# Scores two pairs of heads ahead, and four expert slots moved from the tail into the attention of a batch

**Profile.** How to read it: one execution, slowest core, us unless ns; L and a number is a source line. 1 busy time by engine, 2 the same in 40 slices (tenths; PEclk the granted TensorE clock), 3 DMA queues, 4 the chain that set the end, 5 groups by cost and what they waited for, 6 DMA issues and landing times. The chain is left out here.

```text
span 2584.6 us, 37494 instructions
## 1 busy us (share of the span) xinstructions
PE 1975.7 (76%) x11408; PEld 1418.8 (55%) x11408; DVE 1404.7 (54%) x3538; ACT 1073.8 (42%) x2164; POOL 936.5 (36%) x1307
## 2 busy tenths in 40 slices
PE   5878787768888888878788887878788887567710
PEld 3555555545656565756566565746566565455610
DVE  3655656564656565664656565674746565423322
ACT  3344434433545454535445353535445353223300
POOL 2114232232231313152433425162433525234467
PEclk9888787878999999979989898989989898889965
DMA  4011111021313131242323232142323232355533
GB/s 181 1 33 42 33 34 45 21 80 44 102 44 101 42 98 51 61 142 70 115 71 117 66 105 80 56 146 73 117 66 121 68 96 84 113 158 176 181 116 115
DMA packets 172240, 223.86 MB, mean 87 GB/s; under 512 B 21872, under 2 KB 151552, under 8 KB 170512
## 3 DMA queue, kind: packets, MB, share of 16 engines
q1 hardware_dynamic: 147472, 154.33, 19.1%
q0 software_dynamic: 24576, 67.14, 8.1%
HBM read 129.03 MB, written 100.75 MB: 89 GB/s over the span
## 5 line engine op out<-in xcount | busy, mean ns | idle before, releaser
L916 ACT ACTIVATE probs<-ps_t 128x512 f32<-128x512 f32 (+1 forms) x768 | 397.7, 527 | 673.7 <-PE ps_t L547 670.6
L532 PE MATMUL ps_s<-KT,QT 128*128 128x256 f32 (+2 forms) x1024 | 361.8, 397 | 123.5 <-DVE mmax L1152 85.9
L547 PE MATMUL ps_t<-QT,KT 128*128 128x256 f32 (+2 forms) x1024 | 392.0, 430 | 53.5 <-DVE QT L1172 41.8
L1656 POOL DMA_INDIRECT sorted_x<-h_tok,place_u x256 | 255.0, 996 | 454.5 <-DVE place_u L1431 381.0
L597 PE MATMUL ps_m<-w_exp,hT 128*128 x1280 | 323.4, 397 | 58.2 <-ACT hT L906 45.5
L1152 DVE TENSOR_REDUCE mmax<-ps_s 128x1 f32<-128x512 f32 (+1 forms) x512 | 311.8, 618 | 89.6 <-PE ps_s L535 87.8
L532 PEld LDWEIGHTS ps_s<-KT,QT 128*128 128x128 f32 x1024 | 214.5, 220 | 197.5 <-DVE mmax L1152 111.4
L597 PEld LDWEIGHTS ps_m<-w_exp,hT 128*128 128x128 f32 x1280 | 238.6, 197 | 106.0 <-issue 78.3
L1672 POOL DMA_INDIRECT yg<-sorted_y,row_y x256 | 247.1, 965 | 92.7 <-issue 61.2
L1633 POOL TENSOR_SCALAR_AFFINE_SELECT probs<-probs 128x384 f32<-128x384 f32 x256 | 135.1, 528 | 401.2 <-ACT probs L916 399.6
L1641 POOL TENSOR_TENSOR work<-work 128x512 f32<-128x512 f32 x64 | 87.0, 1360 | 528.7 <-DVE work L1294 528.7
(11 more groups left out here) (174 smaller groups left out, 3011.4 us busy)
## 6 DMA issues: line engine op xcount, KB each, us to landing
xs<-sorted_x SPq DMA_DIRECT2D x320, 128.0 KB, 2.1
sorted_y<-ye SPq DMA_DIRECT2D x160, 256.0 KB, 2.1
x_in<-x SPq DMA_DIRECT2D x16, 512.0 KB, 4.5
x<-x SPq DMA_DIRECT2D x16, 512.0 KB
x_dram<-x SPq DMA_DIRECT2D x16, 512.0 KB, 5.4
sorted_x<-zeros SPq DMA_DIRECT2D x64, 128.0 KB
xc<-x_dram SPq DMA_DIRECT2D x64, 128.0 KB, 2.3
y<-xc SPq DMA_DIRECT2D x64, 128.0 KB, 1.7
```

What stands on the lines that cost most here:

```text
L532: mm(bank[:, at:at + n], QT[:, p, qt * P:(qt + 1) * P], KT[:, h, 0:n], start=True, stop=False, skip_group_check=True)
L547: ins = mm(bank[:, at:at + SEQ - q0], KT[:, h, kt * P:(kt + 1) * P], QT[:, p, q0:SEQ], start=True, stop=True)
L916: nc.scalar.activation(probs[:, h % PROB_BUFS, at:at + n], ps_t[:, f % 2, 0:n], ACT.Exp, scale=SCALE)\
L1656: po.indirect_dma_start(out=sorted_x[k % 2][:, :], out_offset=bass.IndirectOffsetOnAxis(ap=place_u[:, t, j:j + 1], axis=0), in_=h2_tok[:, ...
```

**Starting point.**

| what | value |
|---|---|
| time, median of 3 runs | 2586.53 us (2585.99 to 2586.64) |
| profiled execution: its own time, its span | 2586.29 us, 2584.6 us |
| TensorE (PE) busy | 1975.7 us, 76% |
| VectorE (DVE) busy | 1404.7 us, 54% |
| ScalarE (ACT) busy | 1073.8 us, 42% |
| GpSimd (POOL) busy | 936.5 us, 36% |
| one row maximum, 512 scores or fewer (L1152); two at once (L1149) | 618 ns; 690 ns |
| the maxima's return into QT (L1172) | 692 ns |

**Task.**

```python
h = layernorm(x) * (1 + ca) + sa
x = x + ga * attention(h)            # 16 heads of 16, causal, rotary Q and K, softmax
h = layernorm(x) * (1 + cb) + sb
combine = route(h)                   # 16 experts in 4 groups, 4 per token
for e in range(16):
    y_e = (silu(h @ w_gate[e].T) * (h @ w_up[e].T)) @ w_down[e].T
    out = out + combine[:, e:e+1] * y_e
x = x + gb * out
```

**Modification.** The scores of pair p+2, not p+1, are filled while the transposed scores of pair p are computed; the transposes of the maxima of pair p+1 come early in pair p. `s_at(p, k)` gives the place of a fill in the new order. The scores of pair 1 move to the end of the tail of the batch before. Pairs 6 and 7, which now have no scores beside them, take two slots each, pairs 1 and 3 one each; the tail keeps four (in the first batch of a part, pairs 6 and 7 take two, pair 5 one, and the tail five). The transposes of x for the next batch go into the last pair, `qkv(b+1, 0)` ahead of the last values, and its rotation to the front of the tail. In a slot's second half the transposes of the next tokens come before the down product.

```diff
+TAIL_ORDER = (5, 1, 3, 7, 0, 4, 2, 6)
+IN_TAIL = 4
-PAIR_ORDER = (6, 2, 4, 7, 5, 3, 1, 0)
-FIRST_PAIR_ORDER = (6, 7, 5)
+PAIR_ORDER = (6, 7, 6, 7, 3, 1, 5, 4, 2, 0)
+FIRST_PAIR_ORDER = (6, 7, 6, 7, 5)
...
+def s_at(p, k):
+
+    first = 0 if p == 0 else S_FILLS * p - 1
+    if k == S_FILLS - 1:
+        return s_at(p + 1, 0) + 1 if p + 1 < PAIRS else PAIRS * S_FILLS - 1
+    return first + k + (1 if p and k else 0)
...
             def slot_b(q):
+                if not last_duo(q):
+                    x_transposes(q + 1)
                 if not first_duo(q):
                     down(q - 1)
-                if not last_duo(q):
-                    x_transposes(q + 1)
...
             def attention(b):
                 for p in range(PAIRS):
...
                     fill_t(b, h0, 0)
-                    if more:
-                        fill_s(b, p + 1, 1)
-                    if slot is not None:
-                        slot_a(slot)
+                    if ahead:
+                        fill_s(b, p + 2, 0)
+                    if slots:
+                        slot_a(slots[0])
                     fill_t(b, h0, 1)
-                    if more:
-                        fill_s(b, p + 1, 2)
+                    if p + 1 < PAIRS:
+                        fill_s(b, p + 1, 6)
+                    if len(slots) == 2:
+                        slot_b(slots[0])
+                    if ahead:
+                        fill_s(b, p + 2, 1)
                     fill_t(b, h0, 2)
...
+                    if p + 1 == PAIRS and b < LAST:
+                        pe.wait_ge(s_used.sem, s_used.at(b, PAIRS * S_FILLS))
+                        h1_transposes(b + 1)
                     fill_t(b, h1, 0)
...
                 if b < LAST:
-                    pe.wait_ge(s_used.sem, s_used.at(b, PAIRS * S_FILLS))
-                    h1_transposes(b + 1)
+                    qkv(b + 1, 0)
                 values(b, HEADS // OG - 1, 0)
...
                 if more:
+                    fill_s(n, 1, 0)
                     fill_s(n, 0, 6)
+                    for k in range(1, S_FILLS - 1):
+                        fill_s(n, 1, k)
...
             def attention(b):
...
+                    if ahead:
+                        row_max(b, p + 2, 0)
                     if p + 1 < PAIRS:
-                        maxima(b, p + 1)
                         maxima_in(b, p + 1)
+                    if slots:
+                        gate(slots[0])
+                    if ahead:
+                        row_max(b, p + 2, 1)
+                    if slots:
+                        up(slots[0])
...
                     if b < LAST:
-                        if p == 2:
+                        if p == 4:
                             norm1(b + 1, True)
-                        if p == 4:
+                        if p == 5:
                             norm1(b + 1, False)
...
-                    maxima_in(n, 0)
-                place_tokens(b)
+                place_tokens(b)
+                if more:
+                    row_max(n, 1, 0)
+                    maxima_in(n, 0)
+                    for k in range(1, S_FILLS - 1):
+                        row_max(n, 1, k)
+                    maxima(n, 1)
```

More of the change, by code:

```diff
@@ L68 @@
 TAIL_SLOTS = 8
-PAIR_ORDER = (6, 2, 4, 7, 5, 3, 1, 0)
-FIRST_PAIR_ORDER = (6, 7, 5)
+TAIL_ORDER = (5, 1, 3, 7, 0, 4, 2, 6)
+IN_TAIL = 4
+PAIR_ORDER = (6, 7, 6, 7, 3, 1, 5, 4, 2, 0)
+FIRST_PAIR_ORDER = (6, 7, 6, 7, 5)
 PROLOGUE_PAIR = 4
 def plan():
-    pair_slot, tail_slot, combines = {}, {}, {}
+    pair_slots, tail_slot, combines = {}, {}, {}
     for k in range(1, len(PARTS)):
@@ L81, in plan @@
             count = DUOS[k - 1] * (i + 1) // n - DUOS[k - 1] * i // n
-            extra = count - TAIL_SLOTS
             order = FIRST_PAIR_ORDER if i == 0 else PAIR_ORDER
-            assert 0 <= extra <= len(order)
-            for p in sorted(order[:extra]):
-                pair_slot[b, p] = q
+            in_pairs = min(count - IN_TAIL, len(order))
+            assert 0 <= count - in_pairs <= TAIL_SLOTS
+            for p in sorted(order[:in_pairs]):
+                pair_slots.setdefault((b, p), []).append(q)
                 q += 1
-            for u in range(TAIL_SLOTS):
+            for u in sorted(TAIL_ORDER[:count - in_pairs]):
                 tail_slot[b, u] = q
@@ L95, in plan @@
             combines[b] = pending.pop(0)
-    return pair_slot, tail_slot, combines, pending
-PAIR_SLOT, TAIL_SLOT, COMBINE, LEFT = plan()
+    return pair_slots, tail_slot, combines, pending
+PAIR_SLOTS, TAIL_SLOT, COMBINE, LEFT = plan()
 LEFT_TILES = len(LEFT) * TILES
@@ L102 @@
 LEFT_AT = {s * DUOS[-1] // EARLY_TILES: s for s in range(EARLY_TILES)}
+def s_at(p, k):
[3 more added lines that the diff above has]
+    return first + k + (1 if p and k else 0)
+assert sorted(s_at(p, k) for p in range(PAIRS) for k in range(S_FILLS)) == list(range(PAIRS * S_FILLS))
 def tile_in_part(b, t):
@@ L231, in build @@
         flat = probs[:, :, :].rearrange("p a n -> p (a n)")
-        h1T = flat[:, 0:KC * SEQ].rearrange("p (c n) -> p c n", c=KC)
+        h1T = flat[:, 4 * PROBS:4 * PROBS + KC * SEQ].rearrange("p (c n) -> p c n", c=KC)
         onT = flat[:, KC * SEQ:2 * KC * SEQ].rearrange("p (c n) -> p c n", c=KC)
@@ L483, in batch @@
                             load_residual(COMBINE[b], p - 3)
-                    if (b, p) in PAIR_SLOT:
-                        slot(PAIR_SLOT[b, p])
+                    for q in PAIR_SLOTS.get((b, p), []):
+                        slot(q)
                 for u in range(TAIL_SLOTS):
@@ L520, in fill_s @@
             def fill_s(b, p, k):
-                f = p * S_FILLS + k
+                f = s_at(p, k)
                 wait(pe, s_used, b, f - 1)
@@ L541, in fill_t @@
                 if k == 0 and h % 2 == 0:
-                    pe.wait_ge(s_used.sem, s_used.at(b, (h // 2 + 1) * S_FILLS))
+                    pe.wait_ge(s_used.sem, s_used.at(b, s_at(h // 2, S_FILLS - 1) + 1))
                 wait(pe, exp_done, b, f - 1)
@@ L667, in attention @@
                 for p in range(PAIRS):
[L668 to L671, removed]
+                    h0, h1, ahead = 2 * p, 2 * p + 1, p + 2 < PAIRS
+                    slots = PAIR_SLOTS.get((b, p), [])
                     fill_t(b, h0, 0)
-                    if more:
-                        fill_s(b, p + 1, 1)
-                    if slot is not None:
-                        slot_a(slot)
+                    if ahead:
+                        fill_s(b, p + 2, 0)
@@ L677, in attention @@
+                    if slots:
+                        slot_a(slots[0])
                     fill_t(b, h0, 1)
-                    if more:
-                        fill_s(b, p + 1, 2)
+                    if p + 1 < PAIRS:
[4 more added lines that the diff above has]
+                        fill_s(b, p + 2, 1)
                     fill_t(b, h0, 2)
-                    if more:
-                        fill_s(b, p + 1, 3)
+                    if ahead:
+                        fill_s(b, p + 2, 2)
@@ L683, in attention @@
                     if p and p % 2 == 0:
                         values(b, p // 2 - 1, 0)
-                    if more:
-                        fill_s(b, p + 1, 4)
+                    if ahead:
+                        fill_s(b, p + 2, 3)
+                    if p + 1 == PAIRS and b < LAST:
+                        pe.wait_ge(s_used.sem, s_used.at(b, PAIRS * S_FILLS))
+                        h1_transposes(b + 1)
                     fill_t(b, h1, 0)
-                    if more:
-                        fill_s(b, p + 1, 5)
+                    if ahead:
+                        fill_s(b, p + 2, 4)
@@ L690, in attention @@
                     if p and p % 2 == 0:
                         values(b, p // 2 - 1, 1)
-                    if slot is not None:
-                        slot_b(slot)
+                    if len(slots) == 2:
+                        slot_a(slots[1])
+                    elif slots:
+                        slot_b(slots[0])
                     fill_t(b, h1, 1)
-                    if more:
-                        fill_s(b, p + 1, 6)
+                    if ahead:
+                        fill_s(b, p + 2, 5)
@@ L697, in attention @@
                     fill_t(b, h1, 2)
-                    if p + 2 < PAIRS:
-                        fill_s(b, p + 2, 0)
+                    if len(slots) == 2:
+                        slot_b(slots[1])
                     if p == 0 and b and PART_OF[b] != PART_OF[b - 1]:
@@ L794, in tail @@
                 o_transposes(b, 1)
-                if more:
-                    qkv(n, 0)
                 tail_unit(1)
@@ L887, in _ @@
             pe.wait_ge(setup_a.sem, 2)
-            for k in range(S_FILLS):
+            for k in range(S_FILLS - 1):
                 fill_s(0, 0, k)
+            fill_s(0, 1, 0)
+            fill_s(0, 0, 6)
+            for k in range(1, S_FILLS - 1):
+                fill_s(0, 1, k)
```

(77 more changed lines are left out.)

**Forecast.** TensorE was taken to bound the batches, idling in attention and tail. Gains of 84 us (batches with slots), 36 (without) and 25 (closing run), about 145 us less a little for collisions, gave 2450 us, range 2375 to 2545.

**Effect.** The edit cost 2.4% of the run time.

The changed kernel takes 2647.9 us (median of 4 runs, 2643.09 to 2652.18) against 2586.26 us before: a ratio of 1.0242, with a 95% interval of 1.0218 to 1.0267. It is 61.6 us slower, outside the predicted range and on the other side. The profiled execution took 2652.18 us, its span 2650.3 us.

What follows compares the result with a forecast made beforehand.

Steps and rivals of the forecast that it cites:

- The step that failed: Twelve batches with slots: attention stays at 68 to 70 us, tail falls to 58 to 60; about 7 us each, 84 us.
- The tail: Chain through all engines: four slots fewer remove some 15 us of work, second pair's scores add about 4; 58 to 60 us.
- The attention: With two slots 68.2 us, 53.8 busy; four more slots add 15, second pair's scores take away 4: 68 to 70 us.
- The waits of the transposes for the maxima and of the transposed scores for QT: In attention, 65 and 42 us over the run; one pair more of distance should remove most of that 107 us.
- the 112 us for row maxima: TensorE's wait for VectorE in attention, partly VectorE's own pace; perhaps half of it stays.
- Batches without slots: Four batches: attention falls from 63.1 us by perhaps 13, the tail gains 4; 36 us together.
- The closing run: 40 slots, each waiting 0.96 us for hT; transposing the next x before the down product hides most, about 25 us.
- The prediction's own way to a slower kernel: Tail holds at 62 us or more, attention grows to 75; batches lose 2 us each, about 2600 us; slower at 0.09.
- The stall that it named: In the slower case, crowded pairs 6 and 7 stall on ScalarE, so attention grows to 75 us.

**Why the prediction was wrong.**

The main cause: four expert slots a batch were moved from the tail, where they filled holes, into an attention from which the longer lead had just removed the idle time, and there they cost nearly their full TensorE time. With those slots alone put back, eight in the tail and two in pairs, the changed kernel takes 2499.85 us, not 2647.9: 148 us less, and 3.3% less than the kernel before. These 148 us have two parts, both measured. 66 us were rows of x that came late: with the loading queue taking a pair's slots ahead of the combination's transfers the kernel took 2582.01 us. The other 82 us are the price of the place (72 us with the moved slots one to a pair). Against the 87 us that the lead and the rest of the reordering gain, that leaves the measured loss of about 62 us.

- The step that failed: that four slots more leave the attention at 68 to 70 us while four fewer bring the tail to 58 to 60 us, "about 7 us a batch over twelve batches, 84 us" of gain. A middle batch lost 8.7 us (131.2 to 139.9). In batch 7 the attention took 77.0 us (66.3 before) and the tail 65.7 us (67.9 before).
- The tail: that it is a chain, and can't shrink by the work taken out, was right, but the chain was put too short. Against the kernel with eight slots in the tail its TensorE work fell by 11.2 us and its time by 4.1 us; the waits for the normalised tokens, the projection's input and KT grew by 62 us over the run.
- The attention: the sum of busy time left out the first product of the next batch, which had moved in (about 3 us), and was made from rows at a granted clock of 1.00, where the changed kernel had 0.96. The waits of the transposes for the maxima and of the transposed scores for QT fell as forecast, from 107 to 13 us, with 18 us of waits for the bank that QT's add frees in their place. Of the 112 us for row maxima, of which about half was to go, 90 stayed. An attention in which TensorE is busy 90% of the time has no room for four more slots.
- Not foreseen at all: the order of the loading queue. In the eight batches that combine earlier results, the rows for the slots of the last pair stood behind a store that waits for GpSimd's sum; TensorE waited 6 to 8 us in each, 56 us together, and ran at the lower clock afterwards.
- Batches without slots: 36 us of gain forecast, 14.8 us measured. The direction was right; the term mis-sized was the attention, which was to fall by about 13 us and fell by 4.8 (64.4 to 59.5 us, means of four batches).
- The closing run: 25 us forecast from hiding the wait for hT, nothing measured. That wait (38 us) did vanish, but the read of two weight offsets had been running beside it and now ended last, 38 us; the distance of two slots stayed at 4.77 us. With the read moved ahead of an earlier wait it fell to 3.66 us.
- The prediction's own way to a slower kernel had the right parts, a tail that holds above 62 us and an attention above 75 us, about 2600 us in all, and was given 0.09. The stall that it named, ScalarE in the last pairs, isn't what happened: TensorE's waits for its exponentials came to 25 us in the run, and to 32 us in the faster kernel with the slots put back.

The lead and the slots can't be added up. With the slots left in the tail, the longer lead gains 17 us in batches 0 to 3, nothing in 4 to 7 (543.6 to 542.9 us) and 61 us in 8 to 14 (1018.9 to 957.9 us). Moving the slots (one to a pair) gains 25 us with the scores one pair ahead, where the kernel took 2561.82 us, and costs 72 us with the scores two pairs ahead. In batches 4 to 7 it costs under either lead, 15 and 20 us. In batches 8 to 14 the attention of the kernel before had idle time and a lower clock to give: in batch 14 waits of 3.00 us for row maxima and 5.31 us for masks, and a granted clock of 0.87. The longer lead shortens that attention from 78.2 to 67.4 us, and the moved slots fit into it as it was (77.9 us, clock 1.00); with both it takes 81.4 us. So each half of the change by itself is faster than the kernel before, and together they spend the same idle time. What each of these waits is worth, and what in the lead's order removes the wait for masks, stays open.

**What to carry to other kernels.**

Work that fills the holes of a chain of waits is nearly free there; before moving it, compare what its old place gives back (here 4 us for four slots) with what its new place charges (12 us), and remember that a step which removes the new place's idle time raises the charge (in the attention of batch 14 from nothing to 14 us). When work is packed closer together, walk the program order of the queue that feeds it: a prefetch counted in slots shrinks in time when slots are stacked, and a transfer behind someone else's wait is late however early it stands in the plan. When one wait is hidden, ask what was running beside it, for that ends last next.

**What the runs showed of the hardware that was not expected.**

Reading two offsets from on-chip memory into TensorE's registers, just ahead of the products that use them, cost 1.1 to 1.2 us a slot (a distance of 4.77 us, 3.66 with the read ahead of another wait and 3.55 where no rows were late), and the list of waits names it only "issue". Here a wait cost more than its length: after 7.23 us for rows the four transposes took 1.11 us, not 0.60, and the down products 1.91 us, not 1.03, at a granted clock of 0.50, the lower of the clock's two levels.
